# The last three sequences of a fused audio-tower kernel in another order

### What does this kernel compute?

```python
def _L0_tok_ref(input, W, b):            # CONTEXT = (-3, 0, 3)
    offsets = [c - CONTEXT[0] for c in CONTEXT]
    x = jnp.concatenate([input[:, o:o + (t_out - 1) * SUBSAMPLING + 1:SUBSAMPLING, :] for o in offsets], axis=-1)
    return jnp.einsum('btd,od->bto', x, W) + b
...
    gi = jnp.einsum('ntc,hc->nth', x, Wi)
    gate, u = jnp.split(gi, 2, axis=-1)
    u = jax.lax.conv_general_dilated(u.transpose(0, 2, 1), conv_w, ...) + conv_b[None, :, None]
    u = u.transpose(0, 2, 1)
    fg = jnp.einsum('nth,gh->ntg', u, Wg) + bg
    forget, inp = jnp.split(fg, 2, axis=-1)
    alpha = jnp.exp(-8.0 * jax.nn.softplus(forget_base) * jax.nn.sigmoid(forget))
    beta = jnp.sqrt(1.0 - alpha ** 2 + 1e-06)
    xt = beta * jax.nn.sigmoid(inp) * u
    ...                                   # h = alpha * h + xt along the time axis
    return jnp.einsum('nth,ch->ntc', jax.nn.gelu(gate, approximate=False) * h, Wo)
...
    h = jnp.einsum('bsd,hd->bsh', x, bw1) + b1          # bw = mean|w| * sign(w)
    h = jax.nn.gelu(h, approximate=False)
    out = jnp.einsum('bsh,dh->bsd', h, bw2) + b2
...
h = _L0_tok_ref(x, L0_tok_W, L0_tok_b)
h = h + _L0_attn_ref(_layernorm(h, axis=-1), ...)
h = h + _L0_ffn_ref(_layernorm(h, axis=-1), ...)
```

### What does the change do?

Everything before step 13 stays as it was. The chunks of g(13) form three parts of 3, 3 and 2 in place of 6 and 2; the first part's low part is subtracted by GpSimd, and TensorE begins F(13) with it ahead of C(15) and ends it ahead of E(14), which is then in one piece. In step 15 ScalarE rounds parts of g(14) between the gelus, VectorE multiplies beta by u before the tanh of the input gate is there, and D(15) goes over the chunks of y in the outer loop. The low part of g(14)'s third part is GpSimd's. For sequence 15, VectorE makes the high parts of three of the four parts of g, and adds the scaled product to `h`, to which GpSimd has added the bias. GpSimd finishes sequence 14 after the last low part of g(15), its third tile only after the first tile of 15; SyncE issues tile 0 of sequence 15, then the store of 14, then tiles 1 and 2.

```diff
...
 LAST_PART = ((0, 2), (2, 4), (4, 6), (6, 8))
+THIRD_LAST_PART = ((0, 3), (3, 6), (6, 8))
 TAPS = 4
...
 
+    if at(n, NSEQ - 3):
+        return THIRD_LAST_PART
     return LAST_PART if at(n, NSEQ - 2) or at(n, NSEQ - 1) else PART
+
+
+def hi_count(n, k):
+
+    if n < NSEQ - 2:
+        return 2 * n + k + 1
+    return 2 * n + k + 2 if n == NSEQ - 2 else 2 * n + 4
+
+
+def lo_count(n, k):
+
+    if n < NSEQ - 3:
+        return 2 * n + k + 1
+    if n == NSEQ - 3:
+        return 2 * n + k
+    return 2 * n + 1 + (0, 1, None, 2)[k] if n == NSEQ - 2 else 2 * n + 2 + k
 
...
 
-            def store_tiles(n, p):
-                for t in range(NT):
-                    sp_eng.wait_ge(out_ready, n + 1 + t)
+            def store_tiles(n, p, tiles):
+                for t in tiles:
+                    sp_eng.wait_ge(tile_ready, t + 1)
                     sp_eng.dma_start(out[n][:, t], outb[0:TT, p, t]).then_inc(out_stored[p], 16)
...
                     load(i + 3, 1 - p)
+                if at(i, NSEQ - 1):
+                    store_tiles(i, p, [0])
                 if exists(i - 1):
                     store(i - 1, 1 - p)
+                if at(i, NSEQ - 1):
+                    store_tiles(i, p, [1, 2])
 
             steps(body)
-            store_tiles(NSEQ - 1, (NSEQ - 1) % 2)
             sp_eng.wait_ge(out_stored[0], 16 * (NSEQ // 2))
...
                     pool.wait_ge(out_stored[p], 8 * (n - p))
+                add_residual(n, p)
+
+            def low_side(n, k):
+
+                a, b = parts(n)[k]
+                pool.wait_ge(g_hi, hi_count(n, k))
+                pool.tensor_tensor(g_l[:, a:b], g[:, a:b], raw(g_h[:, a:b]), ALU.subtract).then_inc(g_lo_side, 1)
+
+            def add_residual(n, p):
+
                 for t in range(NT):
...
                     rsqrt(i + 1, 0)
+                if at(i, NSEQ - 2):
+                    low_side(i - 1, 0)
+                    rsqrt(i, 1)
+                    pool.wait_ge(sq_ready, i + 2)
+                    pool.wait_ge(xn2_ready, 3 * i + NT)
+                    pool.wait_ge(out_stored[p], 8 * (i - p))
+                    add_residual(i, p)
+                    low_side(i, 2)
+                    rsqrt(i + 1, 1)
+                    pool.wait_ge(xn2_ready, 3 * (i + 1) + NT)
+                    finish(i - 1, 1 - p)
+                    for t in range(NT):
+                        ins = pool.tensor_tensor(h[0:TT, (i + 1) % NH, t], h[0:TT, (i + 1) % NH, t], row[0:TT, 1],
+                                                 ALU.add)
+                    ins.then_inc(outb_ready, 1)
+                    pool.wait_ge(g_lo, lo_count(i + 1, 3))
+                    for t in range(NT):
+                        if t == 2:
+                            pool.wait_ge(tile_ready, 1)
+                        ins = pool.tensor_tensor(outb[0:TT, p, t], outb[0:TT, p, t], ffn_s[0:TT, t], ALU.add)
+                    ins.then_inc(out_ready, 1)
+                    return
+                if at(i, NSEQ - 1):
+                    return
                 if not at(i, 0) and exists(i + 2):
...
                     act.wait_ge(ff1_done, 8 * n + c + 1)
-                    if c == parts(n)[half][0]:
-
-                        need(act, g_lo, 2 * n + 2 if at(n, NSEQ - 1) else 2 * n if at(n, NSEQ - 2) else 2 * n - 1 + half)
+                    if n > 0:
+                        for k, (a, b) in enumerate(parts(n - 1)):
+                            if c == a and (at(n - 1, NSEQ - 3) and k == 0 or at(n - 1, NSEQ - 2) and k == 2):
+                                act.wait_ge(g_lo_side, 1 if k == 0 else 2)
+                            elif c == a:
+                                act.wait_ge(g_lo, lo_count(n - 1, k))
                     act.activation(g[:, c], ps[:, e_banks(n)[c], 0:T], ACT.Gelu, scale=alpha1[:, c:c + 1],
...
                 ffn_gelu(n - 1, 0)
+                y_part_chunk(n, 0)
                 ffn_gelu(n - 1, 1, [2])
-                y_part_chunk(n, 0)
+                y_part_chunk(n, 1)
+                ffn_hi(n - 1, 0)
                 ffn_gelu(n - 1, 1, [3])
-                y_part_chunk(n, 1)
-                ffn_gelu(n - 1, 2)
                 y_part_chunk(n, 2)
+                ffn_gelu(n - 1, 2, [4])
+                ffn_hi(n - 1, 1)
+                ffn_gelu(n - 1, 2, [5])
+                ffn_hi(n - 1, 2)
                 ffn_gelu(n - 1, 3)
-                for part in range(len(LAST_PART)):
-                    ffn_hi(n - 1, part)
+                ffn_hi(n - 1, 3)
 
...
                     last_tap(i + 1, [1, 2])
-                    u_parts(i + 1, [0])
-                    gate_gelu(i + 1, 1 - p, GATE_ORDER[:1])
-                    u_parts(i + 1, [1])
-                    gate_gelu(i + 1, 1 - p, GATE_ORDER[1:])
-                    u_parts(i + 1, [2])
                     ffn_hi(i - 1, 0)
+                    gate_gelu(i + 1, 1 - p)
+                    u_parts(i + 1)
                     ffn_hi(i - 1, 1)
+                    ffn_hi(i - 1, 2)
                     return
...
                 a, b = parts(n)[half]
-                if at(n, NSEQ - 1) and half in (1, 2):
-                    dve.wait_ge(g_hi_last, half)
-                elif at(n, NSEQ - 1):
-                    dve.wait_ge(g_hi, 2 * (n + 1) + (1 if half == 0 else 2))
+                if at(n, NSEQ - 1) and half < 3:
+                    dve.wait_ge(g_hi_last, half + 1)
                 else:
-                    dve.wait_ge(g_hi, 2 * n + half + 1)
+                    dve.wait_ge(g_hi, hi_count(n, half))
                 dve.tensor_tensor(g_l[:, a:b], g[:, a:b], raw(g_h[:, a:b]), ALU.subtract).then_inc(g_lo, 1)
...
                 ins.then_inc(sq_ready, 1)
-                xb_low(n - 1)
-                ffn_low(n - 2, 0)
+                xb_low(n - 1, BANK_T2_NEXT_LAST)
+                ffn_low(n - 2, 2)
+                dve.wait_ge(beta_ready, n + 1)
+                for c in range(KH):
+                    dve.tensor_tensor(beta[:, c], uc[:, n % 2, c], beta[:, c], ALU.mult).then_inc(ub_ready, 1)
 
...
                     dve.wait_ge(tanh_ready, 6 * n + KH + c + 1)
-                    dve.scalar_tensor_tensor(out=state[:, c], in0=state[:, c], scalar=1.0, in1=uc[:, n % 2, c],
-                                             op0=ALU.add, op1=ALU.mult).then_inc(v_ready, 1)
-
-                def scale_chunk(c):
-                    if c == 0:
-                        dve.wait_ge(beta_ready, n + 1)
-                    dve.wait_ge(v_ready, n + 1 + c)
-                    dve.tensor_tensor(state[:, c], state[:, c], beta[:, c], ALU.mult).then_inc(xt_ready, 1)
+                    dve.wait_ge(ub_ready, c + 1)
+                    dve.scalar_tensor_tensor(out=state[:, c], in0=state[:, c], scalar=1.0, in1=beta[:, c],
+                                             op0=ALU.add, op1=ALU.mult).then_inc(xt_ready, 1)
 
...
                 input_chunk(0)
+                scan_chunk(0)
                 input_chunk(1)
-                scale_chunk(0)
-                scale_chunk(1)
-                scan_chunk(0)
-                input_chunk(2)
                 gated_chunk(0)
                 scan_chunk(1)
-                scale_chunk(2)
+                input_chunk(2)
                 gated_chunk(1)
...
                 ffn_low(n - 1, 0)
-                add_att(n, p)
                 ffn_low(n - 1, 1)
+                add_att_as_it_comes(n)
                 norm(n, p, 1, xn, xn2_ready, t2_done)
-                ffn_low(n - 1, 2)
                 ffn_low(n - 1, 3)
...
             dve.wait_ge(outb_ready, n + 1)
-            dve.wait_ge(out_ready, n)
+            dve.wait_ge(out_stored[p], 16 * (NSEQ // 2 - 1))
             for t in range(NT):
                 dve.wait_ge(ffn_done, n + 1 + t)
-                dve.tensor_tensor(ffn_s[0:TT, t], ffn_tile(n, t), alpha2[0:TT, :],
+                dve.tensor_tensor(outb[0:TT, p, t], ffn_tile(n, t), alpha2[0:TT, :],
                                   ALU.mult).then_inc(ffn_scaled, 1)
                 dve.wait_ge(ffn_scaled, n + 1 + t)
-                dve.tensor_tensor(outb[0:TT, p, t], outb[0:TT, p, t], ffn_s[0:TT, t], ALU.add).then_inc(out_ready, 1)
+                dve.tensor_tensor(outb[0:TT, p, t], outb[0:TT, p, t], h[0:TT, n % NH, t],
+                                  ALU.add).then_inc(tile_ready, 1)
 
...
 
-                banks = BANK_ATT_LAST if at(n, NSEQ - 1) else BANK_ATT
+                if at(n, NSEQ - 1):
+                    for k in range(KH):
+                        pe.wait_ge(y_lo, y_before(n) + 1 + k)
+                        for t in range(NT):
+                            if k == 0:
+                                pe.wait_ge(g_ready, 8 * prev + t + 3)
+                            yh, yl = (y_tile(y, k, t) for y in gated_parts(n))
+                            ins = split_product(ps[0:TT, BANK_ATT_LAST[t], 0:DIM],
+                                                [(yh, wo_h[:, k]), (yh, wo_l[:, k]), (yl, wo_h[:, k])],
```

(65 more changed lines are left out.)

### What did one profiled run look like?

One profiled execution on the slowest core, in us unless ns is written; L12 is line 12 of the kernel. 1 busy time (PEld: TensorE's weight loads), 2 busy tenths in 40 slices (PEclk: granted clock), 3 DMA queues, 4 the chain that ended last, 5 costly groups with the idle time before them and its releaser, 6 DMA issues.

```text
span 584.8 us, 10367 instructions
## 1 busy us (share of the span) xinstructions
PE 569.0 (97%) x3920; PEld 562.9 (96%) x3920; DVE 518.8 (89%) x1134; ACT 441.9 (76%) x664; POOL 193.9 (33%) x199
## 2 busy tenths in 40 slices
PE   9999999999999999999999999999999999999985
PEld 8989889999999999999999999999999999998885
DVE  6889898998989899898999989899898989988874
ACT  5788977959597795968869596886959679597742
POOL 0641236052341605335160432507044260502040
PEclk9999999999999999999999999999999999999999
DMA  8610000101010010101001010100101000000001
GB/s 308 234 42 2 0 2 14 41 2 53 1 43 11 6 48 1 53 1 41 14 1 54 1 53 1 38 17 1 53 1 54 1 14 15 0 27 2 1 26 53
DMA packets 6350, 19.43 MB, mean 33 GB/s; under 512 B 630, under 2 KB 999, under 8 KB 5916
## 3 DMA queue, kind: packets, MB, share of 16 engines
q1 hardware_dynamic: 6156, 18.75, 9.7%
q10 hardware_dynamic: 144, 0.02, 0.0%
HBM read 12.71 MB, written 6.05 MB: 32 GB/s over the span
## 4 chain that ended last, share of the span: by engine, by line
PE 81%; DVE 10%; ACT 5%; issue 2%; DMA 1%; POOL 0%; SPq 0%; ACTq 0%; DVEq 0%
PE ps L1297 78%; PE ps L1369 3%; DVE uc L998 2%; DVE g_l L1072 2%; DVE state L1047 1%; DMA decay<-wtokT 1%; ACT decay L652 1%; DVE state L1055 1%; DVE state L1040 1%; ACT g L678 0%; DVE u_l L1022 0%; DVE u_l L1061 0%; DVE beta L1150 0%; ACT u_h L623 0%; ACT beta L665 0%
## 5 line engine op out<-in xcount | busy, mean ns | idle before, releaser
L419 POOL TENSOR_TENSOR v_l<-v,v_h 128x1230 fp32r<-128x1230 f32 x13 | 44.4, 3414 | 199.7 <-ACT v_h L555 199.7
L1297 PE MATMUL ps<-u_h,wg_h 128*128 128x370 f32 x270 | 91.4, 339 | 0.3 <-DVE u_l L1022 0.2
L1297 PE MATMUL ps<-w_sign,g_l 128*123 128x256 f32 x384 | 89.6, 282 | 1.5 <-DVE g_l L1072 1.5
L1297 PE MATMUL ps<-w_sign,g_h 128*123 128x256 f32 x384 | 89.1, 281 | 1.3 <-DVE g_l L1072 1.3
L1297 PE MATMUL ps<-u_l,wg_h 128*128 128x370 f32 x270 | 89.6, 332 | 0.0
L1297 PE MATMUL ps<-u_h,wg_l 128*128 128x370 f32 x270 | 89.4, 331 | 0.0
L1297 PE MATMUL ps<-xb_h,w_sign 128*128 128x370 f32 x256 | 86.3, 337 | 1.6 <-DVE xb_l L1033 1.6
L1297 PE MATMUL ps<-xb_l,w_sign 128*128 128x370 f32 x256 | 84.8, 331 | 0.0
L998 DVE SCALAR_TENSOR_TENSOR uc<-ps,par,uc 128x368 f32<-128x368 f32 (+2 forms) x144 | 77.5, 592 | 1.6 <-ACT uc L604 0.9
L678 ACT ACTIVATE g<-ps,par,alpha 128x369 f32<-128x369 f32 x128 | 75.3, 700 | 3.6 <-PE ps L1297 3.6
L1297 PEld LDWEIGHTS ps<-w_sign,g_l 128*123 128x123 f32 x384 | 69.2, 184 | 2.0 <-DVE g_l L1072 2.0
(11 more groups left out here) (185 smaller groups left out, 1621.5 us busy)
## 6 DMA issues: line engine op xcount, KB each, us to landing
x_raw<-xT SPq DMA_DIRECT2D x16, 375.0 KB, 8.9
out<-sums SPq DMA_DIRECT2D x15, 369.0 KB
g<-wgT SPq DMA_DIRECT2D x1, 1152.0 KB, 10.4
sums<-w1T SPq DMA_DIRECT2D x1, 1024.0 KB, 12.4
sums<-w1N SPq DMA_DIRECT2D x1, 1024.0 KB, 7.8
decay<-wtokT SPq DMA_DIRECT2D x3, 256.0 KB, 4.6
uc<-wiT SPq DMA_DIRECT2D x1, 768.0 KB, 8.1
uc<-w2T SPq DMA_DIRECT2D x1, 512.0 KB, 3.9
```

The costliest lines, as they stand in the source:

```text
L419: pool.tensor_tensor(v_l[:, :, :, :].rearrange("p j k t -> p (j k t)"), v[:, :, :, :].rearrange("p j k t -> p (j k t)"), raw(v_h[:, :, :, ...
L1297: ins = pe.matmul(acc, a, b, start=(first and k == 0), stop=(last and k == len(pairs) - 1))
```

### How fast was the old version?

| | |
|---|---|
| time, median of 3 runs | 587.6 us (586.64 to 588.51) |
| the profiled execution, its own time | 586.6 us |
| its span | 584.8 us |
| busy share TensorE, VectorE, ScalarE, GpSimd | 97%, 89%, 76%, 33% |
| chain that ended last, shares | PE 81%, DVE 10%, ACT 5%, issue 2%, DMA 1% |
| one output store | 369.0 KB |

### Faster or slower?

The kernel needs nearly the same time, 0.27% more.

The changed kernel takes 588.75 us (median of 20 runs, 588.39 to 589.36), the kernel before 587.34 us (median of 20, 586.29 to 588.74). The ratio is 1.0027, with a 95% interval of 1.0021 to 1.0033: 1.4 us slower. The executions of the kernel before fall into two halves, 586.29 to 587.08 us and 587.60 to 588.74 us, with the median between them and the profiled one (586.6 us) in the lower half; those of the changed kernel lie within 1.0 us of each other. The profiled execution took 588.39 us, its span is 586.5 us against 584.8 us.

The account below looks back on a forecast made before the run. TensorE was taken to set the pace, with the stores behind its last product: 5.7 us more of stores minus 2.8 us of waits is 2.9 us more, 587.6 to 590.5 us, range 585.2 to 592.5 us.

Parts of the forecast that it names:

- The price of the late store: Behind the last product: 369 KB of sequence 14 at 65 GB/s on the tiles' engines, 5.7 us more of stores.
- The gain in TensorE's waits: From 470 us on: removing or filling TensorE's waits for VectorE's low parts brings back 2.8 us.
- the 3.9 us of listed waits: TensorE from 470 us: 1.4 us for u(15), 2.1 us for g, 0.4 us for xb; claimed as the most recoverable.
- The chances: Whole kernel's time against the kernel before: 0.21 faster, 0.18 the same, 0.61 slower.
- The strongest way to the other side: At the end, the store of 14 moves on other engines beside the tiles, leaving only TensorE's gain: 585.0 us; faster had 0.21.

### Why was the prediction right in direction and too high?

**The main cause.** The change is 1.4 us slower because it moves the 369 KB store of sequence 14 behind the first tile of sequence 15, which costs 5.8 us: the kernel before with this part alone took 593.37 us against 587.53 us. The rest of the change brings most of that back: with sequence 14 finished and stored ahead of all tiles, the changed kernel took 583.73 us, 3.8 us less than before. Both terms stand in the two traces. The last addition ends 4.2 us earlier (574.82 for 579.04 us), and the span ends 11.7 us behind it, where it was 5.8 us.

**The price of the late store: right.** The prediction took 369 KB at 65 GB/s on the same engines as the tiles, 5.7 us. Measured: 5.8 us by the run with this part alone, 5.9 us by the two traces. That it runs on the same engines was read from a busy share of 0.17 to 0.20 of the 16 engines, nearly the same for one large store (0.17, 49 GB/s) as for those of the tiles (0.20, 65 GB/s); the kernel after bears it out, with 0.19 while store and tiles are in flight together. That the rows of the store set this limit was shown by a run in which only the late store was cut differently, into 112 and 11 rows in place of 123: then 286 GB/s at a share of 0.92, and 583.85 us in place of 588.75 us. A share of 0.19 is 3 of 16 engines. This is what the Trainium skill states in "DMA: Bandwidth & Descriptors", section "Why a DMA increments its semaphore by 16 and not by 1": a transfer goes to the largest number of engines up to 16 that divides the slowest dimension of both its sides. One that SyncE issues goes, by the same section, to the lowest-numbered ones. By that rule 123 rows give 3 engines, always the same, and 112 rows give 16; the traces agree in the number, with 0.19 and 0.92; which engines carry a store is in no trace here.

**The gain in TensorE's waits: the term that was too small.** The prediction said that no more than the 3.9 us of listed waits could come back, and took 2.8 us of them since some would be left. Nearly nothing was left: 0.4 us for u(15), and the 0.2 us for xn that was there before too. That is 3.5 us of listed waits, 2.1 us for low parts of g, 1.0 us for u(15) and 0.4 us for xb; no run took the parts of the new order one by one. The last addition came 4.2 us earlier, so the 3.9 us were no bound. What the list leaves out is that the products on both sides of a wait no longer overlap: at one wait that went, 0.67 us were lost where 0.52 us are listed. Four waits went; at 0.15 us each, an estimate from this one, that is 0.6 us, about the 0.7 us that are not in the list. With 4.2 us in place of 2.8 us the sum is 5.7 - 4.2 = 1.5 us, against 1.4 us between the medians and 1.7 us between the spans of the two traces. The forecast of 2.9 us was too high by this one term.

**What the sum did not have: TensorE's clock.** Half of the executions of the kernel before took 587.60 us and more. A likely reason is in the trace of the kernel before with the late store alone, whose waits are the same: behind the last of them the granted clock was 0.50 (1.2 GHz) from 565.0 to 568.2 us, and the last addition came 1.1 us later. In the changed kernel's trace the clock is 1.00 up to the last product. So the shorter waits may also spare this loss, in some executions. It is not shown for the kernel before itself, since in its one trace the clock did not fall there.

**The chances.** The most, 0.61, was put on slower. It came out slower, by 0.27% with an interval of 0.21% to 0.33%, and half as much as the forecast. Two terms of 4 and 6 us that go against each other leave a small rest, and an error of 1.4 us in either of them changes that rest by half. With so small a rest, 0.61 on one side was more than the sum could carry, and that the sign held owes something to the other term, which was right to 0.2 us.

**The strongest way to the other side** was that the store of 14 would move on other engines. It doesn't, with 123 rows. The run that cut its rows to 112 and 11 comes near to this way, since at a share of 0.92 the store was spread over more engines than the tiles; the time, 583.85 us, was 1.2 us below the 585.0 us that the prediction gave for it (587.6 minus its 2.8 us would be 584.8 us).

**What GpSimd's later additions avoid.** The change also puts off GpSimd's last addition to sequence 13 until VectorE has written xn(15). When it was moved back ahead of GpSimd's subtraction for g(14), with 14 stored early, the kernel took 583.64 to 585.64 us, median 584.92 us, in place of 583.73 us. In the traced execution, the longest, two subtractions of VectorE took 3.41 us in place of 1.73 us beside it, TensorE waited 2.0 us for xn, and behind this wait its granted clock was 0.50; three of the seven executions took 583.64 to 583.75 us, no more than without the move. So putting an addition off can pay, here in some executions, as long as the store that hangs on it still ends under other work. Sequence 14 shows both sides. Finished early, its addition made a subtraction of VectorE take 2.46 us in place of 0.93 us and the last addition come 0.8 us later. Finished late, after nearly all of TensorE's work was done, it cost the 5.8 us of its store.

### What carries over to other kernels?

Work that is put off to clear the critical path takes its transfer with it: before moving an addition, look at when its store will be issued, and whether it will still end under computation. Behind the last product the sum goes by bytes and by the engines that carry them, so read the DMA share as well as the rate. A share that stays at 0.19 for any number of stores points at a few engines that carry them all; here other rows for one store raised it to 0.92 and took 4.9 us off the time. Where the engine that sets the pace waits, the listed waits are no upper bound of what can come back: 3.5 us of them went here, and 4.2 us came back.

### What did the runs show of the hardware?

The rate of a store depended on its rows by a factor of four and more: 49 to 70 GB/s at a share of 0.17 to 0.20 with 123 rows, 286 GB/s at 0.92 with 112 rows, both from the same buffer to the same output in the same queue.

VectorE's additions and subtractions grew longer where GpSimd was adding when they began: the addition of a tile of 123x256 took 0.67 us beside a GpSimd addition of 0.74 us, and 0.42 us without one; a subtraction of 128x738 took 2.46 us beside a GpSimd addition of 2.16 us, and 0.93 us without one. They ended 0.28 us and 0.77 us behind GpSimd's addition, as if they had waited for nearly the whole of it. GpSimd's addition of 123x768 in its turn took 2.47 us where it began 0.16 us into such a subtraction (560.78 us and 560.62 us in the kernel after), and 1.85 us in the kernel before with none beside it. So the one that began second was held up. The Trainium skill, "SBUF — State Buffer", says in "Who interferes with whom" that a VectorE instruction with two inputs in SBUF contends with a GpSimd instruction that reads SBUF. VectorE's instructions here have both inputs in SBUF, so the traces agree.

TensorE's granted clock fell from 1.00 to 0.50 (1.2 GHz) while products were left to do in two of the traces: for the stretch from 563.2 to 566.5 us behind a wait of 2.0 us, and for that from 565.0 to 568.2 us behind waits of 1.1 us and 0.4 us. In the trace of the kernel before, with waits of 1.1 us and 0.4 us at the same place, it stayed at 1.00, so the waits alone did not decide it.
